# Expert layer regrouped: weights stationary over 512 rows, overflow picks in float32 grains of 32 rows

## The diff under test

Experts are now unrolled. Every expert has 512 slots (`MAIN`), four blocks of 128, and runs in steps: one step takes 128 of the 1,024 hidden columns, with the weights of gate and up stationary and the 512 slots' transposed rows moving (24 matmuls of 512 columns), and then the down product of the step before (12 matmuls of 512 columns), which accumulates over the expert's 8 steps in four PSUM banks. The hidden values come out already transposed. The last expert makes its 8 steps twice, each time for 256 slots. An expert's picks beyond 512 go to grains of 32 rows, which are computed in plain float32 from the unsplit weights, after the gate and up products of step 4, in a loop over a number read from a table; they are added to `acc` in quarters of rows. The weights lie in DRAM as one chunk per step. Cut to its core:

```diff
-MAX_BLOCKS = (TOP_K * TOKENS + E * (P - 1)) // P
-COLUMNS = MAX_BLOCKS + 3
+MAIN = TOP_K * TOKENS // E
+BLOCKS = MAIN // P
+MAIN_COLUMNS = E * BLOCKS
+GRAIN = 32
+LANES = P // GRAIN
+MAX_GRAINS = (TOP_K * TOKENS - TOP_K * MAIN) // GRAIN
+TAIL_COLUMNS = MAX_GRAINS // LANES
+COLUMNS = MAIN_COLUMNS + TAIL_COLUMNS
 PARTS_OF_WEIGHT = 2
+CHUNK = KD * 2 * P + D
+RAW_AT = 3
+PASSES = [(e, None) for e in range(E - 1)] + [(E - 1, 0), (E - 1, 1)]
+STEPS = [(e, half, f) for e, half in PASSES for f in range(KF)]
+WEIGHT_SLOTS = 3
+NEXT_ROWS = {1: 0, 2: 1, 3: 2, 4: 3}
+TAIL_AFTER = 4
+PRODUCTS_AT, FILTERS_AT = 5, 6
...
+        raw = sb("raw", [P, KF, CHUNK])
+        w_hi = sb("w_hi", [P, WEIGHT_SLOTS, CHUNK], f32r)
+        w_lo = sb("w_lo", [P, WEIGHT_SLOTS, CHUNK], f32r)
+        xT = [xT_even, sb("xT_odd", [P, 2, KD, MAIN], f32r)]
+        hT = sb("hT", [P, 2, 2, MAIN], f32r)
+        silu = sb("silu", [P, MAIN])
+        hidden = sb("hidden", [P, 2, MAIN])
...
+        def each_grain(eng, e, body):
+
+            first, end = grains_before(eng, table, e), grains_before(eng, table, e + 1)
+            with eng.If(end > first):
+                with eng.Fori(first, end) as g:
+                    body(g)
...
+            for e in range(1, E):
+                wait_apart(sp, tail_down_done, grains_before(sp, table, e) + 1, sp_passed)
+                for f in range(KF):
+                    sp.wait_ge(w_ok, (e - 1) * KF + f + 1)
+                    load_chunk(e, f)
...
+            for n in range(BLOCKS):
+                gather(n)
+            for i in range(BLOCKS):
+                pool.wait_ge(row_in[i], 16)
...
+            for e in range(E):
+                pool.wait_ge(added, 16 * (1 + BLOCKS * e))
+                each_grain(pool, e, grain)
+                if e + 2 < E:
+                    for n in range(BLOCKS * (e + 2), BLOCKS * (e + 3)):
+                        gather(n)
+                wait_apart(pool, tail_added, 16 * (grains_before(pool, table, e + 1) + 1), passed)
+                if e == E - 1:
+                    wait_apart(pool, tail_row_in, 16 * (grains_before(pool, table, E) + 1), passed)
+                for n in range(BLOCKS * e, BLOCKS * (e + 1)):
+                    pool.wait_ge(added, 16 * (1 + n))
+                    add_block(n)
...
+            def weigh_y(s):
+                e, half, f = STEPS[s]
+                act.wait_ge(down_done, s + 1)
+                act.wait_ge(values_ok, 1)
...
+                for i in blocks_of(half):
+                    n = BLOCKS * e + i
+                    nc.scalar.activation(y_row[:, i, :], y_ps[i][:, :], ACT.Copy, scale=row_value[:, n:n + 1]).then_inc(y_ok, 1)
...
+                gate_act(s)
+                hT_high(s)
...
+                if f in NEXT_ROWS and e + 1 < E:
+                    xT_high(BLOCKS * (e + 1) + NEXT_ROWS[f])
...
+            def first_product(s, t):
+                e, half, f = STEPS[s]
+                out = (gate_ps, up_ps)[t][:, tokens_of(half)]
+                x_hi, x_lo = (xT[e % 2][:, part, :, tokens_of(half)] for part in range(2))
+                for k in range(KD):
+                    at = slice((2 * k + t) * P, (2 * k + t + 1) * P)
+                    hi, lo = (w[:, s % WEIGHT_SLOTS, at] for w in (w_hi, w_lo))
+                    nc.tensor.matmul(out, hi, x_hi[:, k], start=(k == 0), stop=False)
+                    nc.tensor.matmul(out, lo, x_hi[:, k], start=False, stop=False)
+                    last = nc.tensor.matmul(out, hi, x_lo[:, k], start=False, stop=(k == KD - 1))
+                return last
+
+            def down(s):
+                e, half, f = STEPS[s]
+                pe.wait_ge(hT_ok, s + 1)
+                if f == 0 and e:
+                    pe.wait_ge(y_ok, BLOCKS * e)
+                hi, lo = (w[:, s % WEIGHT_SLOTS, KD * 2 * P:CHUNK] for w in (w_hi, w_lo))
+                for i in blocks_of(half):
+                    h_hi, h_lo = (hT[:, s % 2, part, i * P:(i + 1) * P] for part in range(2))
+                    nc.tensor.matmul(y_ps[i][:, :], h_hi, hi, start=(f == 0), stop=False)
+                    nc.tensor.matmul(y_ps[i][:, :], h_hi, lo, start=False, stop=False)
+                    last = nc.tensor.matmul(y_ps[i][:, :], h_lo, hi, start=False, stop=(f == KF - 1))
                 last.then_inc(down_done, 1)
...
+            def grain(g):
+                wait_apart(pe, tail_row_in, 16 * (g + 1), passed)
                 for k in range(KD):
+                    last = nc.tensor.transpose(xT_ps[:, k * GRAIN:(k + 1) * GRAIN], tail_row[0:GRAIN, k * P:(k + 1) * P], ident[0:GRAIN, 0:GRAIN])
+                last.then_inc(tail_xT_done, 1)
+                pe.wait_ge(tail_xT_ok, g + 1)
+                pe.wait_ge(tail_y_ok, g + 1)
+                for t, into, done in ((0, tail_ps[:, 0:2 * P], tail_gate_done), (1, xT_ps[:, 2 * P:4 * P], tail_up_done)):
+                    for k in range(KD):
+                        for j in range(LANES):
+                            last = nc.tensor.matmul(
+                                into[j * GRAIN:(j + 1) * GRAIN], tail_xT[:, k * GRAIN:(k + 1) * GRAIN],
+                                raw[:, 2 * j:2 * j + 2, (2 * k + t) * P:(2 * k + t + 1) * P], start=(k == 0), stop=(k == KD - 1))
+                    last.then_inc(done, 1)
+                pe.wait_ge(tail_hidden_ok, g + 1)
+                for h in range(2):
+                    last = nc.tensor.transpose(tail_ps[:, (2 + h) * P:(3 + h) * P], tail_hidden[:, h * P:(h + 1) * P], ident[:, :])
+                last.then_inc(tail_hT_done, 1)
+                pe.wait_ge(tail_hT_ok, g + 1)
+                for m in range(KF):
+                    lane, h = divmod(m, 2)
+                    for j in range(LANES):
+                        last = nc.tensor.matmul(
+                            tail_ps[j * GRAIN:(j + 1) * GRAIN, 0:P], tail_hT[:, h * P + lane * GRAIN:h * P + (lane + 1) * GRAIN],
+                            raw[:, m, KD * 2 * P + j * P:KD * 2 * P + (j + 1) * P], start=(m == 0), stop=(m == KF - 1))
+                last.then_inc(tail_down_done, 1)
...
+            for n in range(BLOCKS):
+                next_rows(n)
+            for s, (e, half, f) in enumerate(STEPS):
+                if s % KF == 0:
+                    pe.wait_ge(xT_ok, BLOCKS * (e + 1))
+                pe.wait_ge(w_ok, s + 1)
+                if s:
+                    pe.wait_ge(silu_ok, s)
+                first_product(s, 0).then_inc(gate_done, 1)
+                if s:
+                    pe.wait_ge(hidden_ok, s)
+                first_product(s, 1).then_inc(up_done, 1)
+                if s == 0:
+                    find_weights(0)
+                    find_weights(1).then_inc(values_done, 1)
+                if s == 1:
+                    spread_tails()
+                if f in NEXT_ROWS and e + 1 < E:
+                    next_rows(BLOCKS * (e + 1) + NEXT_ROWS[f])
+                if f == TAIL_AFTER and half != 1:
+                    pe.wait_ge(xT_ok, min(BLOCKS * (e + 2), MAIN_COLUMNS))
+                    for i in range(KF):
+                        pe.wait_ge(raw_in[i], 16 * (e + 1))
+                    each_grain(pe, e, grain)
+                if s:
+                    down(s - 1)
+            down(len(STEPS) - 1)
...
             sp.wait_ge(filters_out, FILTERS_FREE + 16 * QUARTERS * CHUNKS)
-            sp.wait_ge(lasting.w2_ok, 2 * E)
-            load_filters(0)
-            sp.wait_ge(lasting.w13_ok, KD * E)
+            sp.wait_ge(lasting.up_done, KF * (E - 1))
+            for i in range(3):
+                load_filters(i)
             sp.wait_ge(lasting.pair_end_ok, 1)
             for b in range(PAIR):
-                wait_apart(sp, lasting.added, sp.value_load(table[0:1, E + b:E + b + 1], min_val=16, max_val=16 * (MAX_BLOCKS + 1)), lasting.sp_passed)
+                wait_apart(sp, lasting.added, sp.value_load(table[0:1, E + b:E + b + 1], min_val=16, max_val=16 * (1 + MAIN_COLUMNS)), lasting.sp_passed)
                 load_rows(b)
-            last = last_block_of(sp, table, E - 1)
-            wait_apart(sp, lasting.down_done, last + 1 + FREE, lasting.sp_passed)
-            sp.wait_ge(rows_in[PAIR - 1], 16)
-            load_filters(1)
-            wait_apart(sp, lasting.added, 16 * (last + 2), lasting.sp_passed)
+            sp.wait_ge(lasting.added, 16 * (1 + MAIN_COLUMNS))
             load_rows(2)
             load_rows(3)
-            for i in range(2, len(HEAD_SEQUENCE)):
+            for i in range(3, len(HEAD_SEQUENCE)):
```

More of the change, by code:

```diff
@@ L310, in experts_part @@
         pad_id = sb("pad_id", [P, 1])
+        lane_at = sb("lane_at", [P, 1], i32)
+        lane_part = sb("lane_part", [P, 2], i32)
+        lane_id = sb("lane_id", [P, 3])
         rev = sb("rev", [P, E])
[L312 to L322, removed]
+        thresholds = sb("thresholds", [P, BLOCKS])
+        expert_base = sb("expert_base", [P, E, TILES])
+        expert_end = sb("expert_end", [P, E])
```

(209 more changed lines are left out.)

495 lines of the change are left out of this document (246 added, 249 removed).

## The computation

```python
# x: (4, 512, 16, 32), 2048 tokens of width D = 512; E = 8 experts, F = 1024, TOP_K = 2
x = x + L0(_gn(x))            # mixture of experts
x = x + L1(_gn(x))            # three layers of causal depthwise convolutions (3, 7, 15 taps)
x = x + L2(_gn(x))            #   and a mixing matrix per head
x = x + L3(_gn(x))

# L0
logits = x @ gate_w.T
top_logit, top_idx = top_k(logits, 2)
gw = softmax(top_logit)
for e in range(8):
    we = sum(where(top_idx == e, gw, 0), axis=1)
    y = silu(x @ w1[e].T) * (x @ w3[e].T) @ w2[e].T
    out = out + we[:, None] * y
```

## Baseline

| what | value |
|---|---|
| time, median of 3 (lowest to highest) | 1032.89 us (1032.17 to 1033.36) |
| the profiled execution's span | 1033.0 us |
| PE busy, share of span | 992.5 us, 96% |
| PEld / DVE / ACT / POOL busy | 829.1 / 498.2 / 323.2 / 255.8 us |
| PE busy between 79 and 485 us | 406.00 of 406.00 us, at clock 1.00 |
| PE busy between 557 and 616 us | 59.00 of 59.00 us |
| PE busy between 690 and 700 us | 3.19 of 10.00 us, at clock 0.69 |
| first gate matmul of the experts | starts at 61.31 us |
| down matmuls (fp32r, 512 columns) | 280 + 280 + 280, 35 blocks of 8 + 8 + 8 |
| ACT L617, xT_hi, 128x512 | 0.60 us |
| DVE L867, xT_lo, 128x512 | 0.69 us |
| DMA, gathered rows of the first block | 3.52 us |

### Profiler output for the unedited kernel

One profiled execution on the slowest core, in us unless ns is written; L12 is line 12 of the kernel. 1 busy time (PEld: TensorE's weight loads), 2 busy tenths in 40 slices (PEclk: granted clock), 3 DMA queues, 4 the chain that ended last, 5 costly groups with the idle time before them and its releaser, 6 DMA issues.

```text
span 1033.0 us, 14467 instructions
## 1 busy us (share of the span) xinstructions
PE 992.5 (96%) x5077; PEld 829.1 (80%) x5078; DVE 498.2 (48%) x660; ACT 323.2 (31%) x437; POOL 255.8 (25%) x359
## 2 busy tenths in 40 slices
PE   4989999999999999999999999968999999999998
PEld 3568888888888888888887888857988898889787
DVE  6763263145136246116337155146733896489411
ACT  2613252144144144125235244122511222122223
POOL 1011112121112112111212111112534245424531
PEclk9999999999999999999999999998999999999999
DMA  9576118934971994981893994975467747674668
GB/s 371 234 263 206 22 30 334 392 107 180 393 259 28 397 393 128 409 303 28 335 389 129 396 376 138 406 222 169 143 204 169 219 143 203 165 223 144 192 152 226
DMA packets 98786, 238.12 MB, mean 231 GB/s; under 512 B 10048, under 2 KB 64576, under 8 KB 83840
## 3 DMA queue, kind: packets, MB, share of 16 engines
q1 hardware_dynamic: 90528, 214.54, 57.6%
q0 software_dynamic: 8080, 23.07, 9.5%
q10 hardware_dynamic: 144, 0.07, 0.0%
HBM read 129.91 MB, written 111.94 MB: 234 GB/s over the span
## 4 chain that ended last, share of the span: by engine, by line
PE 75%; DMA 8%; DVE 6%; issue 5%; SPq 4%; ACT 1%; POOL 0%; ACTq 0%; DVEq 0%; POOLq 0%
PE gate_ps L1020 15%; PE up_ps L1020 15%; PE y_ps L1007 10%; PE head_ps L1598 6%; PE head_ps L1594 6%; PE head_ps L1595 6%; PE y_ps L1010 5%; DMA w_raw<-in_w13T 4%; PE hT_ps L1032 2%; SPq L460 2%; DMA ring<-filters 1%; PE xT_ps L997 1%; DMA rowed<-acc 1%; PE head_ps L1613 1%; PE head_ps L1614 1%
## 5 line engine op out<-in xcount | busy, mean ns | idle before, releaser
L1020 PE MATMUL gate_ps<-front 128*128 128x512 f32 x560 | 176.4, 396 | 2.2 <-DVE xT_lo L867 1.5
L1020 PE MATMUL up_ps<-front 128*128 128x512 f32 x560 | 173.2, 390 | 0.0
L1594 PE MATMUL head_ps<-split,ring 128*128 128x256 f32 (+1 forms) x459 | 158.9, 346 | 4.0 <-DMA ring<-filters 2.4
L1598 PE MATMUL head_ps<-split,ring 128*128 128x256 f32 (+1 forms) x459 | 155.3, 338 | 2.2 <-DVE split L1396 2.2
L1595 PE MATMUL head_ps<-split,ring 128*128 128x256 f32 (+1 forms) x459 | 153.8, 335 | 0.0
L882 DVE TENSOR_TENSOR hidden<-silu,up_ps 128x1024 f32<-128x1024 f32 x35 | 42.7, 1221 | 228.7 <-ACT silu L641 228.7
L1020 PEld LDWEIGHTS up_ps<-front 128*128 128x128 f32 x560 | 105.4, 188 | 22.3
L1020 PEld LDWEIGHTS gate_ps<-front 128*128 128x128 f32 x560 | 102.6, 189 | 22.8 <-DVE front L831 1.8
L528 POOL DMA_INDIRECT acc<-y_row,put x35 | 67.4, 1927 | 214.4 <-ACT y_row L629 214.4
L641 ACT ACTIVATE silu<-gate_ps 128x1024 f32<-128x1024 f32 x35 | 35.9, 1024 | 267.5 <-PE up_ps L1020 267.5
L1007 PE MATMUL y_ps<-w_hi,hT_hi 128*128 128x512 f32 x280 | 112.2, 401 | 1.2 <-ACT hT_hi L623 1.2
(11 more groups left out here) (198 smaller groups left out, 1435.1 us busy)
## 6 DMA issues: line engine op xcount, KB each, us to landing
filters<-rows SPq DMA_DIRECT2D x56, 1568.0 KB
w_raw<-in_w13T SPq DMA_DIRECT2D x32, 1024.0 KB, 16.4
ring<-filters SPq DMA_DIRECT2D x15, 1536.0 KB, 6.6
w_raw<-in_w2T SPq DMA_DIRECT2D x16, 1024.0 KB, 6.0
ring<-filters SPq DMA_DIRECT2D x144, 64.0 KB, 4.1
ring<-filters SPq DMA_DIRECT2D x12, 768.0 KB, 4.8
ring<-filters SPq DMA_DIRECT2D x15, 384.0 KB, 3.7
ring<-filters SPq DMA_DIRECT2D x9, 512.0 KB, 4.0
```

The costliest lines, as they stand in the source:

```text
L1020: last = nc.tensor.matmul(o[:, n, :], a[:, k, :], b[:, k, t, n * 512:(n + 1) * 512], start=(k == 0 and a is xT_hi and b is w13_hi), stop=( ...
L1594: nc.tensor.matmul(place, kernel_hi, x_hi, start=(u == 0 and a == 0), stop=False)
L1598: nc.tensor.matmul(place, kernel_hi, x_lo, start=False, stop=False)
```

## Measured

Run time went up by 3.0%.

The kernel takes 1064.43 us (median of 4 runs, 1063.09 to 1065.67) against 1033.12 us before on the same chip: ratio 1.0296, interval 1.0277 to 1.0315. It is 3% slower, where 1038 us had been forecast, with a range from 1010 to 1062. The profiled execution spans 1062.5 us, 29.5 us over that of before.

The account below looks back on a forecast made before the run. PE was taken to bound the experts: 544 us of work plus 5 (start), 18 (waits), 6 (bounds), 48 (grains), 6 (slow matmuls), ending near 689 us as before. With 8 more before the first head: 1038 us, range 1010 to 1062.

Parts of the forecast that it names:

- 2,304 matmuls of 512 columns: PE in the experts: 0.228 us each, 525 us; about 544 with row transposes, routing products and 256-column matmuls.
- the stops cost 24 us of idle time: After step 4: PE waits for the next rows' split, 18 us over seven experts, and reads loop bounds, 6 us.
- 6 us of slow matmuls: Experts, after short idle times: matmuls run at half speed, 0.43 us each; 6 us allowed.
- The two small terms: After step 4: 6 us for PE reading its loop bounds, 6 us for half-speed matmuls after idle times.
- reading the bounds has a price of its own: After step 4: PE's reading of its loop bounds adds 6 us, besides 18 us of waits.
- four grains cost 48 us: Picks over 512 in three experts: four grains of 12 us, products 7 to 8, chain over DVE and ACT 4 to 5.
- the start costs 5 us: Before the experts' first product: four gathers and splits must come first, adding 5 us.
- the last expert's halves cost 8 us at the end: After the last product: batch 1 needs the third block, finished with the second half; first head after 20 us, not 12.
- the other side: Strongest opposing case: grains cost 8 us, step-4 waits hide behind queued matmuls, kernel ends near 1008 us; chance of faster 0.38.

## Review

### Why the prediction was wrong

The main cause of the slowdown is a place once per expert, after the gate and up products of step 4, where TensorE waits for the next expert's rows to be split, then reads loop bounds and may compute grains. Moving this place one step later, with all work kept, took the kernel from 1064.4 to 1031.6 us. Emptying it of grains gave 1033.8 us, and removing it altogether 982.7 us; these two kernels leave out the picks beyond 512 of an expert. So the steps themselves do save TensorE's time, 5% against the kernel before, and the place gives back more: 30.7 us for the four grains and up to 51.1 us for the stops themselves. Of the 51.1, the profiles put 49.2 between the first and the last product of the experts; 2.75 lie ahead of the first product.

- **That 2,304 matmuls of 512 columns would take 0.228 us each, 544 us with their surroundings: right.** A full step of 36 takes 8.16 us, 0.227 each. Seven experts of 8 such steps are 457 us, the last expert's 16 half steps 4.26 us each, 68 us, and transposes and routing products 18 us: 543 us.
- **That the stops cost 24 us of idle time (18 for the wait, 6 for reading the bounds) and 6 us of slow matmuls: the step that failed.** The wait was right, in its mechanism and its size: the split of the next rows queues behind that of the hidden rows on ACT and DVE, and held PE about 2.35 us in seven stops, 16.5 in all. The two small terms were not. What stands behind the wait, until the next matmul, took 1.7 to 1.8 us in six stops, 4.66 in the first and 1.1 in the last, 16.4 us in place of 6. PE has nothing queued then, so this time comes on top of the wait. And the slow matmuls took 13.8 us in place of 6: so much longer was PE busy with the same products with empty stops than without stops. After 4.15 us of idle time seven matmuls started 0.43 us apart in place of 0.23. TensorE ran at 1.2 in place of 2.4 GHz there (the granted clock is 0.50 from 597.1 to 599.5 us). The Trainium skill, page TensorE: Matmul & The Clock Gate, section "What's actually happening", says that the array's clock is halved after idleness and restored by sustained work; the trace agrees here, with 0.43 and 0.23 us, and not at the start of the kernel (below).
- **That reading the bounds has a price of its own: only where the queue is empty.** One step later PE was busy 40.0 of 40 us around a stop without a grain. The reads then pass while queued matmuls run. In the kernel with the later stop and free adds, pauses without a releaser sum to 7.4 us (3.5, 1.5 and twice 1.2 us), in place of 32.9. The Trainium skill, page Advanced Engine Details and Errata, section "Sequencer Loop", says that the sequencer puts engine instructions in a queue, where they wait for semaphores, and executes control instructions itself; the busy 40 us agree. Why some of these pauses are long isn't shown. In the 4.66 us of the first stop, and in the pauses of 3.5 and 3.3 us that the two kernels with the later stop have, the queue that loads instructions moved one packet of 0.02 MB; in the 1.7 to 1.8 us of the other six stops it moved none. Loading of code is thus the likely reason for the long ones; no run tests it.
- **That four grains cost 48 us, 12 each: too high.** The number of grains was right. Their four column groups do run side by side: 32 passes of 256 columns in 1.93 us. One grain took 7.9 us in steady state, 5.7 for its products where 7 to 8 had been forecast and 2.2 for the rest where 4 to 5 had, and about 10 when it was first after a stop; taking all four out gained 30.7 us. By luck this error of 17 us hid most of the one above.
- **That the start costs 5 us: half of it.** It cost 9.8. The four gathers and splits took 11.4 us from the first gather to the first product, in place of 5.8; that is the forecast 5 us. Another 4.1 us came earlier. The matmuls that find the rows waited 1.33 us in place of 0.33 for DVE tables that are 56 columns wide in place of 42, and then the granted clock was 0.5 from 50 to 62 us. The wait and the fall are two costs: with the stops taken out, and with the last expert in one pass, the same wait of 1.33 us came with a clock of 1.00 over the same 12 us, and the first gather was issued at 56.6 and 56.4 us in place of 59.7 (55.6 before). So the wider tables cost about 1 us and the fall of the clock about 3. The first product came between 68.0 and 71.4 us in the runs that share this start.
- **That the last expert's halves cost 8 us at the end: right.** From the last product to the first head 20.1 us passed in place of 12.1, because batch 1 needs the third block, which the second half computes. What was missed is the passage between the halves. The first half's result may be copied only when all four chained adds of the expert before have landed, 43 us after the first was issued, under heavy weight and filter traffic. The weight splits queue behind that copy, and PE waited 7.2 us, with slow matmuls behind it. Letting the adds of an expert run free of each other took 9.4 us off. One pass for the last expert took 5.9 us off.
- **The sum itself was off.** The terms (61.3 us to the first product before, then 5, 544, 18, 6, 48 and 6, then 20 to the first head and the 332 behind it) make 1040.4 us, not 1038. And the other side, grains of 8 us and hidden waits, is by the same terms 982 us and not 1008, below the stated range.

The misses against these terms are 21 us more for stops, 17 less for grains, 5 more for the start and 9 for the starved half: 18 of the 24 us between 1040.4 and 1064.4. About 6 us stay unassigned, or 9 if the 2.75 us of the start that stand in the 51.1 are counted only once.

### What to carry to other kernels

A point where TensorE must drain before it may go on costs its idle time and then the half-clock stretch behind it; when it recurs per expert or per tile, price both from the trace, and place the point so that what it waits for ended a step earlier. Register reads and branches cost little on an engine with work queued ahead of them (7.4 us in all here), and their full length behind a wait that emptied the queue (16.4 us here). When adds into DRAM are chained, look at who waits for the last of them: here a copy on ScalarE, and behind it the splits of the next weights.

### What was not expected of the hardware

- Float32 matmuls with 32 stationary columns each, in four column groups, took 1.9 us for 32 of 256 columns at full clock, and 3.6 us for the same 32 right after a stop of 4.2 us.
- One indirect add of 128 rows of 2 KB took 5.1 us from issue to landing at the quiet end of the experts; in a chain beside weight and filter transfers the next add was issued 8.3 to 13.6 us after the one before.
- The clock fell behind one pause and not behind another of nearly the same length. After 3.30 us without a matmul, in the kernel with the later stop, the next ones started 0.37 to 0.43 us apart; after 3.47 us, in the kernel with the later stop and free adds, they started 0.23 us apart at a granted clock of 1.00.
- Before the experts the clock stayed at half for twelve microseconds with PE busy 12.00 of 12.00 us: 0.51 from 50 to 62 us in four of the seven kernels that share this start. It was 1.00 in two of them and 0.86 in one, behind the same pause of 1.33 or 1.34 us. Neither why it fell in some nor why it did not come back sooner is shown.
